# GAT and attention block: row factors by ScalarE with per-partition shifts, small and full-width elementwise work moved to GpSimd, two more score masks on VectorE, and a new order of work

**Profile.** How to read it: one execution, slowest core, us unless ns; L and a number is a source line. 1 busy time by engine, 2 the same in 40 slices (tenths; PEclk the granted TensorE clock), 3 DMA queues, 4 the chain that set the end, 5 groups by cost and what they waited for, 6 DMA issues and landing times.

```text
span 870.8 us, 13374 instructions
## 1 busy us (share of the span) xinstructions
PE 760.8 (87%) x4291; PEld 459.3 (53%) x4291; DVE 738.8 (85%) x1683; ACT 660.5 (76%) x1123; POOL 361.2 (41%) x454
## 2 busy tenths in 40 slices
PE   5758699999999899989999899989999998988752
PEld 2537475647465565647465564646474564643221
DVE  5555779889898999999898999899998999998851
ACT  2244478778889797888888797888888896989862
POOL 9212322243525253443525253443526153535353
PEclk9898999999999999999999999999999999999985
DMA  6000303030302112030302111030302021022100
GB/s 232 12 2 13 85 12 87 14 85 1 97 14 73 38 41 70 13 86 13 97 13 74 38 51 60 14 85 26 85 13 75 25 67 31 17 70 55 32 12 25
DMA packets 36630, 42.54 MB, mean 49 GB/s; under 512 B 4160, under 2 KB 29888, under 8 KB 36288
## 3 DMA queue, kind: packets, MB, share of 16 engines
q1 hardware_dynamic: 35696, 40.39, 15.8%
q10 hardware_dynamic: 848, 1.11, 0.4%
HBM read 12.13 MB, written 4.19 MB: 19 GB/s over the span
## 4 chain that ended last, share of the span: by engine, by line
PE 64%; DVE 22%; issue 6%; ACT 4%; DMA 1%; POOL 1%; SPq 0%; DVEq 0%; ACTq 0%; POOLq 0%
PE side L1315 12%; PE sc L1437 10%; PE oacc L1458 9%; PE side L1370 7%; PE side L1244 7%; DVE probs L1086 7%; PE side L1292 5%; DVE low L948 4%; PE side L1333 3%; PE side L1393 3%; PE side L1282 3%; PE sc L1435 2%; PE side L1346 2%; DVE arg L873 2%; DVE arg L869 1%
## 5 line engine op out<-in xcount | busy, mean ns | idle before, releaser
L1086 DVE TENSOR_TENSOR probs<-sc,neg_heads 128x1024 f32<-128x1024 f32 x192 | 228.6, 1212 | 4.9 <-PE oacc L1458 4.0
L694 ACT ACTIVATE probs<-probs 128x1024 f32<-128x1024 f32 x192 | 198.3, 1050 | 16.8 <-DVE probs L1086 16.6
L1437 PE MATMUL sc<-Qs,Ks 99*128 99x512 bf16 x512 | 156.3, 381 | 35.3 <-DVE probs L1086 32.0
L1458 PE MATMUL oacc<-probs,v 128*32 128x512 f32 x1024 | 131.7, 610 | 0.3 <-ACT probs L694 0.2
L465 POOL TENSOR_SCALAR var<-mv 128x4 f32<-128x4 f32 x64 | 16.0, 250 | 264.5 <-DVE mv L1062 261.7
L1315 PE MATMUL side<-h,att 128*128 128x257 f32 x512 | 120.3, 383 | 1.1 <-DVE att L887 1.1
L1315 PEld LDWEIGHTS side<-h,att 128*128 128x128 f32 x512 | 94.7, 190 | 26.4 <-ACT pos L642 8.6
L1437 PEld LDWEIGHTS sc<-Qs,Ks 99*128 99x128 bf16 x512 | 45.3, 98 | 114.6 <-issue 47.5
L1292 PE MATMUL side<-Wfc,out 128*128 128x258 f32 x256 | 70.8, 413 | 6.0 <-ACT low L626 4.6
L472 POOL TENSOR_TENSOR rstd<-var,minus_half 128x4 f32<-128x4 f32 x64 | 66.4, 1038 | 0.0
L456 POOL TENSOR_TENSOR low<-low,neg_T 128x1024 f32<-128x1024 f32 x16 | 34.1, 2133 | 76.6 <-DVE low L948 76.6
(11 more groups left out here) (151 smaller groups left out, 1524.9 us busy)
## 6 DMA issues: line engine op xcount, KB each, us to landing
Qs<-att SPq DMA_DIRECT2D x96, 128.0 KB, 2.4
Ks<-att SPq DMA_DIRECT2D x96, 128.0 KB, 2.4
xT<-in_x_cols_dram SPq DMA_DIRECT2D x16, 256.0 KB, 2.8
x_nat<-in_x_dram SPq DMA_DIRECT2D x16, 256.0 KB, 2.6
out_dram<-y1n SPq DMA_DIRECT2D x16, 256.0 KB, 2.0
probs<-in_adj_rows_dram SPq DMA_DIRECT2D x1, 1024.0 KB, 8.7
probs<-in_adj_cols_dram SPq DMA_DIRECT2D x1, 1024.0 KB, 10.4
probs<-in_attention_rows_dram ACTq DMA_DIRECT2D x1, 384.0 KB, 5.5
```

Source lines behind the costliest of these rows:

```text
L694: nc.scalar.activation(probs[:, unit % 2, s, :, :], src, ACT.Exp, scale=SCALE).then_inc(S["probs_ready"][p], 1)
L1086: nc.vector.tensor_tensor(probs[:, unit % 2, s, :, :], sc[k % 2][:, :, :], neg_heads[:, 2 * jp:2 * jp + 2, :], ALU.add).then_inc(S["masked ...
L1437: last = nc.tensor.matmul(sc[k % 2][:, i, :], Ks[p][:, g * GH + s, j * P:(j + 1) * P], Qs[p][:, g * GH + s, :], start=(k in DVE_MASKED), s ...
L1458: last = nc.tensor.matmul(oacc[s * STRIP:(s + 1) * STRIP, :], v[p][:, 2 * jp + i, g, s, :], probs[:, unit % 2, s, i, :], start=(jp == 0 an ...
```

**Starting point.**

| | us |
|---|---|
| median of 3 runs | 877.37 (872.51 to 877.46) |
| profiled execution, its own time | 872.57 |
| its span | 870.8 |
| TensorE busy | 760.8 (87%) |
| VectorE busy | 738.8 (85%) |
| ScalarE busy | 660.5 (76%) |
| GpSimd busy | 361.2 (41%) |

**Reference program.**

```python
def _gat(inp, adj_mask, W, a):
    h = jnp.matmul(inp, W)
    f1 = jnp.matmul(h, a[:F_, 0])
    f2 = jnp.matmul(h, a[F_:, 0])
    e = jax.nn.leaky_relu(f1[:, :, None] + f2[:, None, :], ALPHA)
    if adj_mask is not None:
        e = jnp.where(adj_mask[None, :, :] > 0, e, NEG_INF)
    att = jax.nn.softmax(e, axis=2)
    return jax.nn.elu(jnp.einsum('bij,bjf->bif', att, h))
# L0: x (16, 512, 128)
out = relu(x @ mlp1_w + mlp1_b)                    # width 256
out = elu(_gat(relu(out), None, W_fc, a_fc)) + out       # GAT 1, no mask
out = relu(out @ mlp2_w + mlp2_b)                  # width 128
out = relu(elu(_gat(relu(out), adj, W_hand, a_hand)) + out)  # GAT 2, masked
x = layernorm(x + out)
# L1: q, k, v of x, 8 heads of 16
scores = where(adj > 0, q @ k.T / 4, -1e9)
t = softmax(scores) @ v
y = layernorm(x + t, ln1_g, ln1_b)
y = layernorm(y + relu(y @ w1 + b1) @ w2 + b2, ln2_g, ln2_b)
out = layernorm(x + y)
```

**Change tried.**

- GAT 1 factors: VectorE no longer forms three 128x4 arguments from the columns of `h1`. It forms three 128x1 shifts, ScalarE does three Exp of 128x4 with the shift as its bias and the scale as an immediate, and VectorE limits one of the three results (the limit was on the argument; it is now on the factor).
- GAT 2: the row terms (8 instructions of 128x4, 6 before) and the second half of the mask go from VectorE to GpSimd.
- `residual1` and `residual3` go from VectorE to GpSimd.
- `DVE_MASKED` goes from 12 to 14 of the 16 units, so units 3 and 11 lose their identity products on TensorE.
- In `finish_gat2` the two additions change places. All five lists and the bank of each side product are new.

```diff
-FACTOR_LIMIT = 40.0
+FACTOR_LIMIT = math.exp(40.0)
-DVE_MASKED = (0, 1, 2, 4, 5, 6, 8, 9, 10, 12, 13, 14)
+DVE_MASKED = (0, 1, 2, 3, 4, 5, 6, 8, 9, 10, 11, 12, 13, 14)
...
 # GpSimd
+            def row_terms2(a):
+                pool.wait_ge(S["fmax2_ready"][p], count("fmax2_ready", a, T))
+                nc.gpsimd.tensor_tensor(s2[p][:, :], h2[p][:, :, 0], fmax2[p][:, :], ALU.add
+                                        ).then_inc(S["s2_ready"][p], 1)
+                nc.gpsimd.tensor_scalar(f2s[p][:, :], h2[p][:, :, 1], ALPHA, None, ALU.mult
+                                        ).then_inc(S["f2s_ready"][p], 1)
...
+                pool.wait_ge(S["s2_ready"][p], count("s2_ready", a, 6))
+                nc.gpsimd.tensor_tensor(row2[p][:, 0, :], h2[p][:, :, 0], m2[p][:, :], ALU.subtract
+                                        ).then_inc(S["row2_ready"][p], 1)
+                nc.gpsimd.tensor_tensor(row2[p][:, 1, :], row2[p][:, 1, :], m2[p][:, :], ALU.subtract
+                                        ).then_inc(S["row2_ready"][p], 1)
+            def mask_arguments2(a, h):
+                pool.wait_ge(S["arg2_ready"][p], count("arg2_ready", a, T, 2 * h + 2))
+                nc.gpsimd.tensor_tensor(low[p][:, 2 * h:2 * h + 2, :], low[p][:, 2 * h:2 * h + 2, :],
+                                        neg_T[:, 2 * h:2 * h + 2, :], ALU.add
+                                        ).then_inc(S[f"argm{h}_ready"][p], 1)
+            def residual1(b):
+                nc.gpsimd.tensor_tensor(attn[p][:, :, :], attn[p][:, :, :], xc[p][:, :, :], ALU.add
+                                        ).then_inc(S["y1_ready"][p], 1)
+            def residual3(b):
+                nc.gpsimd.tensor_tensor(attn[p][:, :, :], attn[p][:, :, :], xc[p][:, :, :], ALU.add
+                                        ).then_inc(S["y3_ready"][p], 1)
...
 # ScalarE
             def factors1(a):
-                nc.scalar.activation(fac1[p][:, :, :], arg1[p][:, :, :], ACT.Exp).then_inc(S["fac1_ready"][p], 1)
+                act.wait_ge(S["arg1_ready"][p], count("arg1_ready", a, 3))
+                for i, column, scale in ((1, 1, 1.0), (2, 1, ALPHA), (0, 0, 1.0 - ALPHA)):
+                    nc.scalar.activation(fac1[p][:, i, :], h1[p][:, :, column], ACT.Exp, scale=scale,
+                                         bias=shift1[p][:, i:i + 1]).then_inc(S["fac1_ready"][p], 1)
...
 # VectorE
             def arguments1(a):
-                nc.vector.tensor_scalar(g[:, 0, :], h1[p][:, :, 0], fmax1[p][:, 0:1], 1.0 - ALPHA,
-                                        ALU.add, ALU.mult).then_inc(S["arg1_ready"][p], 1)
-                nc.vector.tensor_scalar(g[:, 1, :], h1[p][:, :, 1], fmax1[p][:, 0:1], None,
-                                        ALU.subtract).then_inc(S["arg1_ready"][p], 1)
-                nc.vector.tensor_scalar(g[:, 2, :], h1[p][:, :, 1], fmax1[p][:, 0:1], ALPHA,
-                                        ALU.subtract, ALU.mult).then_inc(S["arg1_ready"][p], 1)
-                nc.vector.tensor_scalar(g[:, 0, :], g[:, 0, :], FACTOR_LIMIT, None, ALU.min
-                                        ).then_inc(S["arg1_ready"][p], 1)
+                for i, factor in enumerate((1.0 - ALPHA, -1.0, -ALPHA)):
+                    nc.vector.tensor_scalar(shift1[p][:, i:i + 1], fmax1[p][:, 0:1], factor, None, ALU.mult
+                                            ).then_inc(S["arg1_ready"][p], 1)
+            def clamp1(a):
+                dve.wait_ge(S["fac1_ready"][p], count("fac1_ready", a, 3))
+                nc.vector.tensor_scalar(fac1[p][:, 0, :], fac1[p][:, 0, :], FACTOR_LIMIT, None, ALU.min
+                                        ).then_inc(S["clamp1_ready"][p], 1)
...
             def one_round(a, b, c, d, e, f, g):
...
-                mask_scores(e, 12)
-                bound_scores(c, 1)
-                mask_scores(e, 13)
                 arguments2(c, 0)
                 arguments2(c, 1)
                 arguments2(c, 2)
                 arguments2(c, 3)
-                mask_arguments2(c)
+                mask_scores(e, 12)
+                mask_scores(e, 13)
...
```

More of the change, by code:

```diff
@@ L1 @@
+import math
 from contextlib import ExitStack
@@ L277, in gnn_kernel @@
         PREP = 4 * HC + 4 + 1 + 2
[L278 removed]
+        MASKS = 5 + T
         BOUND_STEPS = 9
@@ L529, in one_round @@
             def one_round(a, b, c, d, e, f, g):
-                query_cols(d)
+                affine2(g)
                 inverse_deviation(f, 1)
[L532 to L535, removed]
+                row_terms2(c)
+                residual3(g)
                 low_part(d, 0)
                 low_part(d, 1)
+                column_masks(b)
+                affine1(f, 0)
                 affine1(f, 1)
-                head_masks(d)
-                mask_arguments2(c)
+                mask_arguments2(c, 0)
+                mask_arguments2(c, 1)
+                keep_x1(e)
+                inverse_deviation(g, 3)
                 inverse_deviation(f, 2)
-                column_masks(b)
+                add_bias2(f)
                 inverse_deviation(c, 0)
                 finish_gat1(b, 0)
-                affine2(f)
                 finish_gat1(b, 1)
+                head_masks(c)
+                residual1(e)
+                query_cols(c)
             rounds(one_round)
@@ L747, in one_round @@
             def one_round(a, b, c, d, e, f, g):
+                factors1(b)
+                high_part(d, 0)
+                high_part(d, 1)
                 exp_scores(e, 6)
                 exp_scores(e, 7)
-                high_part(d, 0)
-                high_part(d, 1)
-                relu_out2(c)
+                normalise(f, 1, 0)
+                copy_v(d)
+                normalise(f, 1, 1)
                 exp_scores(e, 8)
[L754 to L757, removed]
+                copy_y1T(f)
+                low_branch2(c, 0)
+                low_branch2(c, 1)
+                low_branch2(c, 2)
+                low_branch2(c, 3)
+                relu_out1(a, 0)
+                take_group(e, 0)
                 exp_scores(e, 9)
-                copy_h1(b, 3)
-                relu_out1(a, 0)
+                relu_hid(f)
+                relu_out1(a, 1)
                 exp_scores(e, 10)
                 exp_scores(e, 11)
[L763 to L775, removed]
                 exp_att2(c, 0)
                 exp_att2(c, 1)
+                copy_h1(a, 0)
+                exp_scores(e, 12)
                 exp_scores(e, 13)
                 exp_scores(e, 14)
+                positive2(c, 0)
                 exp_scores(e, 15)
-                normalise(g, 3, 1)
-                exp_scores(d, 0)
-                positive2(c, 0)
+                normalise(g, 3, 0)
                 positive2(c, 1)
@@ L786, in one_round @@
                 elu_twice2(c, 1)
+                normalise(g, 3, 1)
                 positive1(b, 0)
-                exp_scores(d, 1)
                 positive1(b, 1)
                 elu_twice1(b, 0, 0)
-                exp_scores(d, 2)
-                exp_scores(d, 3)
                 elu_twice1(b, 0, 1)
+                exp_scores(d, 0)
                 positive1(b, 2)
-                take_group(e, 1)
-                normalise(f, 2, 0)
                 positive1(b, 3)
-                normalise(f, 2, 1)
-                copy_v(d)
                 elu_twice1(b, 1, 0)
                 elu_twice1(b, 1, 1)
+                normalise(f, 2, 0)
+                copy_h1(a, 1)
+                take_group(e, 1)
+                exp_scores(d, 1)
+                copy_h1(a, 2)
+                copy_h1(a, 3)
                 normalise(c, 0, 0)
+                exp_scores(d, 2)
                 normalise(c, 0, 1)
-                copy_h1(a, 1)
-                copy_h1(a, 2)
+                exp_scores(d, 3)
+                relu_out2(b)
+                copy_x1T(c)
+                keep_occupied(b)
+                normalise(f, 2, 1)
+                copy_h2(b, 0)
+                copy_h2(b, 1)
                 exp_scores(d, 4)
-                copy_x1T(c)
                 exp_scores(d, 5)
@@ L1187, in one_round @@
                 arguments2(c, 3)
-                mask_arguments2(c)
+                mask_scores(e, 12)
+                mask_scores(e, 13)
+                bound_scores(d, 4)
+                bound_scores(c, 1)
+                statistics(g, 3)
                 load_range(d)
-                prepare_hand(a)
+                residual2(f)
                 mask_scores(e, 14)
@@ L1212, in one_round @@
                 normalise1(b, 2)
+                normalise1(b, 3)
+                mask_scores(d, 1)
+                row_masks(b)
+                normalise_heads(e, 0)
+                mask_scores(d, 2)
+                mask_scores(d, 3)
+                residual0(b, 0)
+                residual0(b, 1)
+                local_max1(a)
+                normalise_heads(e, 1)
                 mask_scores(d, 4)
-                normalise1(b, 3)
```

(133 more changed lines are left out.)

190 lines of the change are left out of this document (73 added, 117 removed), and 8 rows, old and new, of the table SIDE.

**Outcome.** New time over old: 0.9307, so faster.

The change made the kernel faster: 815.22 us (813.59 to 815.59, 4 runs) against 876.16 us (872.51 to 877.46, 4 runs), a ratio of 0.9307 with a 95% interval of 0.9274 to 0.934. That is 61 us less; the forecast was 845 us with a range of 824 to 864.

The account below looks back on a forecast made before the run. TensorE was taken to bound the round; fewer identity products and between unchanged and halved idle time bring it to 44.5 us, 2.1 less for about 15 rounds: 877 less 32 is 845 us, range 824 to 864.

Parts of the forecast that it names:

- TensorE bounds the round, and VectorE stands right behind it: Steady phase before the change: TensorE busy 43.7 us of a 46.6 us round, VectorE 43.4, ScalarE 39.1, GpSimd 20.4.
- TensorE's remaining idle time: TensorE's 2.9 us idle per round: if it stays, the round takes 45.1 us; if VectorE's slack halves it, 43.7.
- the three arguments: GAT 1 arguments that VectorE loses: one took 1.3 us although only 128x4, the other two were put near 1.2.
- The price of the identity products: TensorE loses four identity products of 0.379 us in each round, 1.5 us, and comes to 42.2 us.
- VectorE's sum: VectorE's busy time per round, with two masks gained and other work lost, falls by some 5 us to about 38.3.
- GpSimd's too: GpSimd's sum per round: with one mask, two sums and nine small instructions more, near 27 us, far from a bound.
- The half mask: Half of the GAT 2 mask that VectorE loses, counted as 1.94 us less in each round.
- The round was taken too short: The steady round of the kernel before was taken as about 46.6 us.
- the count: About 15 rounds, each 2.1 us shorter, give 32 us less.
- filling and draining: The start and end of the kernel, outside the steady rounds, were expected to hardly change.
- The way to the other side: GpSimd chain of row terms (about 3 us) and mask halves (4.3) delays TensorE: 1 us more per round, 893 us; slower 0.05.

**Why the direction was right and the size was not.**

The main cause of the 61 us is that TensorE, which bounds a round, no longer stands still: its idle time fell from 2.88 to 0.05 us in each round, its busy time from 45.67 to 44.74, and the round from 48.55 to 44.79. What let it run is VectorE's relief by 4.5 us a round together with an order made for it. With the row terms, the mask half and the two sums put back on VectorE and all else as changed, the kernel took 860.7 us instead of 815.2, and TensorE idled 2.5 us a round again.

**"TensorE bounds the round, and VectorE stands right behind it" held.** In the changed kernel a round is TensorE's busy time and nothing else, and TensorE's waits before ended with VectorE's masks.

**The step that failed is TensorE's remaining idle time.** The prediction let it stay at 2.9 us or halve, and settled in between; it went to 0.05. It counted VectorE's relief as slack in a sum, where the slack matters by its place: the chain of waits before shows about 12 us of a round on VectorE without a break, 3.5 of them in the three small arguments. With nothing but the three arguments replaced by three shifts and a limit, which takes 3.1 us out of the stretch, the round fell by 2.3 us and the time by 27 us, to 847.9. That this holds for whatever leaves the stretch is argued from this one run: with the three arguments moved and not replaced, new waits took most of the gain, and the time was 866.3.

**The price of the identity products was too high.** It was put at four times 0.379 us, 1.5 a round. That is the time from start to end of one product; in a row of products they start 0.22 us apart, so four cost 0.87. From the chain before, an identity product, the score product on it, and the next identity product:

```profile
414.63 0.21 PE sc L1435
414.84 0.22 PE sc L1437
415.06 0.22 PE sc L1435
```

TensorE's busy time fell by 0.93. The Trainium skill, "TensorE: Matmul & The Clock Gate", section "Back-to-back issue gap", gives about 216 ns for 512 columns as the isolated gap and about 131 ns as the sustained figure of a stream. Here the page and the trace differ: in a stream that is busy for 44.73 of 44.78 us these products start 0.22 us apart, and 131 ns was found nowhere.

**VectorE's sum was right, and GpSimd's too.** For VectorE the forecast was a fall by about 5 us, measured 4.5; for GpSimd about 27 us a round, measured 27.1. But the three arguments were taken at 1.2 us each as if that were work. They were blocked by GpSimd: moved to a moment when GpSimd was idle they took 0.23 us, and the three 128x1 shifts that take their place are not blocked even beside a GpSimd instruction (0.27 us for all three). Put back alone into the changed kernel, the old factors had one of the three blocked (1.14 us) and cost 9 us, instead of the 27 in the old order. The half mask was taken at 1.94 us of work as well, and some 0.9 of it were a wait for GpSimd's half.

**The round was taken too short, and the count held.** The prediction took 46.6 us where a steady round is 48.55; its stretches of 46.6 us missed 1.95 us of TensorE's busy time and none of its idle time (2.87 us). So its new round of 44.5 us lies near the measured 44.79 by luck. It took 15 rounds. The transpose that occurs once per batch first starts at 28.0 us and last at 717.9 before, 20.2 and 656.0 after: 54.1 us over 15 intervals, 7.8 from the earlier start, and 4.9 given back in a longer tail, 57.0 of the span. So filling and draining changed by 3 us, and 15 times 3.6, the mean over all intervals, replaces 15 times 2.1.

**The way to the other side was priced about right, and is not what makes other orders slow.** It named the row terms and both mask halves in one chain on GpSimd, and put it at 1 us a round, 893 us in all (15 more on 877 make 892). All the new work in the old order took 961 us, but TensorE's waits behind the mask halves are 11.8 us of that, 0.9 in each of 13. With the new factors and two more masks in the old order, and nothing moved to GpSimd, the kernel already took 926 us, so most of the loss comes with the two masks at their places in the old lists. In the changed kernel the row terms, nine instructions on GpSimd and not the eight of the list of changes, take 2.0 us instead of the 3 forecast, both halves take 4.25 us, and TensorE waits 0.6 us behind them in the whole run.

**No part can be priced alone.** The new order with the old work took 948 us, the old order with the new work 961, the changed kernel with only two masks given back 937, and the old order with the factors and two more masks 926: each is worse than the 875 of the kernel before, and all together give 815. The new factors alone gained 27 us in the old order. That the other parts need each other is shown for these two orders; whether another order would have served 12 masks as well was not tried.

**What to carry to other kernels.**

Measure a round between two occurrences of one instruction, read the chain of waits over exactly one round, and count what leaves the second engine's stretch of it at most of its price (3.1 us gave 2.3 here), down to the first engine's sum. Price a bound engine's products by the spacing of their starts, not by their mean duration. In a kernel whose engines follow fixed lists, move work and order together, and look where a PSUM buffer is given back: two masks of 1.2 us, given back to the engine that frees the buffer late, cost 122 us.

**What the runs showed of the hardware.**

- The VectorE instructions of 128x4 elements from SBUF looked at here took 0.16 to 0.23 us alone and 0.47 to 1.30 us when they met a GpSimd tensor instruction, and then ended within 0.03 us of a GpSimd instruction's end. This hit a tensor with a pointer scalar (1.14 to 1.30 us), one with a constant (0.47) and two SBUF tensors (1.26 and 1.08). A shift of 128x1 at nearly the same place took its usual 0.14 us. The Trainium skill, "VectorE: DVE Perf Modes", section "Mode 2×_2P — use both read ports for one tensor", says that an instruction with one tensor input uses both read ports when the outermost dimension longer than one is even, or odd and equal in source and destination. The blocked instructions with one tensor fit the even case. A 128x1 instruction has no dimension longer than one, so the page leaves it open, and the run decides: it was not blocked. No odd size above one was tried.
- A VectorE sum of two 128x1024 tensors in SBUF, started while GpSimd ran one like it, took 1.95 and 2.52 us, and ended 1.08 us behind GpSimd's end both times.
- The price depends on the moment, so any shift of a list brings other instructions under it: two masks more in VectorE's old order, and two row terms went from 0.16 to 1.26 and 1.08 us.
- After TensorE had stood still for 2.12 us the granted clock of the next stretch, from 437.0 to 440.3 us, was 0.55, and the same four products took 3.2 us instead of 1.72.
